# A transformer block on one core: routing weights that travel with the rows, and a combination cut into smaller pieces

## The chip, the core and the metric

The kernel runs on one core of one Trainium2 chip. A core has TensorE (PE, matrix products), VectorE (DVE), ScalarE (ACT) and GpSimd (POOL), and SyncE (SP), which here only issues transfers. Each works through its own list of instructions in order, and they hand work to each other by counting semaphores: an instruction that waits holds up all that stand behind it on its engine. SBUF is the memory on the chip, PSUM the one that TensorE writes its sums to. The metric is device microseconds of one execution.

## The reference

The input x is 4 x 1024 tokens of 128 numbers, in float32. Two sublayers follow each other, each as x + layernorm(f(layernorm(x))): attention with 8 heads and a bias by distance, and a mixture of experts.

```python
probs = softmax(xn @ router_w.T);  topk_p, topk_i = top_k(probs, 2)
rw = topk_p / sum(topk_p)                       # two weights a token
dispatch = the first 640 tokens of each of 8 experts
eout = (silu(xg @ rg) * (xg @ ru)) @ rd         # every expert on its tokens
routed = scatter_add(eout * w)
shared = silu(x @ sg) * (x @ su) @ sd           # for all tokens
x = x1 + layernorm(shared + routed)
```

## The kernel before

Tokens are handled in 4 batches of 8 tiles of 128 tokens, and at the end in 8 halves of 4 tiles (half n is batch n // 2). The kernel has four stages. Attention runs in 8 groups (a batch, four heads each), to about 665 us; beside it GpSimd and VectorE normalise the tokens, choose two experts for each and scatter the token rows to the experts' slots in DRAM (`scatter`). The shared expert of batches 0 and 1 follows, to about 741 us. Then come the 8 experts, to 834 us, and then the shared expert of batches 2 and 3 with the combination.

**The shared expert** (`shared` on each engine) takes 16 steps a batch; steps 0 to 31 are those of batches 2 and 3. In step k TensorE makes a gate and an up product in PSUM (and, in some steps, part of the down products of an earlier half). ScalarE applies silu to the gate (L1139); VectorE multiplies that by the up product, "product k" (L1934); ScalarE copies product k-1 to float16 (L1001); VectorE subtracts the copy to get the low part (L1925, "the low part of step k-1"). TensorE may be two steps ahead of VectorE, as the PSUM buffers are two. `store_sums` (ScalarE, L1147) copies a half's down products from PSUM.

**The experts** (`expert`): rows are loaded, transposed, split in a high and a low part (`rows_lo` on VectorE, L1971), and go through eight such steps (VectorE's L1988 and L1978). After the down products ScalarE copies the output to `eo` (`store_out`, L1203) and GpSimd scatters its rows to the tokens' two places in DRAM, `y_dram` (L947). The weights are not in it yet. `dst_of` holds the destinations, which travelled beside the rows in column D of `xfw`.

**The combination** of half n: SP loads the two rows of each token (`ye`); ScalarE weighs the first ones (`weigh`, L1238) and GpSimd the second ones (L964) and adds them (L966); GpSimd adds the shared sums (`join`, L973); VectorE makes mean and variance (`sum_statistics`, L2029, L2032, L2035); GpSimd takes the power -1/2 (L775); VectorE standardises (`sum_standardise`, L2042); GpSimd adds x1 (`add`, L980); SP stores.

The order is written by hand. Tables say at which of the 32 steps an engine does a piece of the combination, behind its own work of that step: `STATISTICS_AT` and `STANDARDISE_AT` for VectorE, `WEIGH_AT` and `CHOICE_AT` for ScalarE. GpSimd's order is the loop at L987 to L995. The last half is done by itself at the end of VectorE's list (L2062 on).

## Time and profile before

| | |
|---|---|
| time, median of 3 runs | 937.86 us (937.05 to 938.76) |
| the profiled execution | 937.76 us, of which 936.0 are its span |
| busy: PE, DVE, ACT, POOL | 840.2, 678.5, 591.9, 271.2 us |
| mean granted TensorE clock | 0.977 of full speed |

The span runs from the first to the last instruction of the profile. Busy shares are means over stages that have different limits, so a change to one stage is judged by that stage's own rows. In a timeline the bracket behind an instruction gives the idle time of its engine before it, and the engine that ended it. "x4" means four instructions of a kind in a row, told together.

### The profile page before, as it was taken

The numbers are of one execution on the slowest core, as the hardware profiler recorded it, in microseconds if no ns is written. First come the engines' busy times: TensorE is split into PE (matmuls) and PEld (weight loads), VectorE is DVE, ScalarE is ACT, GpSimd is POOL, SyncE is SP. The second block draws the span as 40 slices with busy tenths as digits, with TensorE's granted clock in tenths as the row PEclk, the third lists the DMA queues.
The fourth block names the chain that finished last, engine by engine and source line by source line (L and its number), as shares of the span: only waits on it lengthen the run. The fifth ranks groups of instructions, "written<-read, shape, count | busy, mean of one in ns | idle before, by whom it ended". The sixth has DMA issues, their size and how long they took to land.

```text
span 936.0 us, 17655 instructions
## 1 busy us (share of the span) xinstructions
PE 840.2 (90%) x6275; PEld 417.3 (45%) x6275; DVE 678.5 (72%) x1624; ACT 591.9 (63%) x866; POOL 271.2 (29%) x276
## 2 busy tenths in 40 slices
PE   4469799999999999999899999999879999998773
PEld 2124244335434434534343443444446677764433
DVE  7678776676687677588578758762577778876994
ACT  6976447856765775684676667546545677767651
POOL 7130241001322043150215133025233024444773
PEclk9789999999999999999999999999989999999997
DMA  6420740040040041013004004000201123304311
GB/s 183 111 96 1 190 129 23 2 91 2 1 113 1 2 99 39 2 32 82 4 7 117 1 2 112 3 5 13 70 5 34 51 79 116 106 29 119 99 35 35
DMA packets 55051, 52.38 MB, mean 56 GB/s; under 512 B 5833, under 2 KB 41552, under 8 KB 54970
## 3 DMA queue, kind: packets, MB, share of 16 engines
q1 hardware_dynamic: 51642, 46.59, 18.6%
q0 software_dynamic: 3328, 4.73, 1.6%
q8 instruction: 49, 0.80, 0.4%
q14 instruction: 32, 0.26, 0.1%
HBM read 20.72 MB, written 16.02 MB: 39 GB/s over the span
## 4 chain that ended last, share of the span: by engine, by line
PE 67%; DVE 15%; ACT 6%; issue 5%; DMA 2%; POOL 2%; SPq 1%; DVEq 0%; ACTq 0%; POOLq 0%
PE psX L1370 12%; PE psX L1321 11%; PE psS L1396 10%; PE psS L1397 10%; DVE mxh L1711 3%; PE psS L1447 3%; DVE probs L1925 3%; PE psS L1448 2%; PE psS L1449 2%; PE psS L1399 2%; PE psX L1447 2%; PE psX L1449 2%; PE psX L1448 2%; DVE V L1934 2%; PE psX L1324 1%
## 5 line engine op out<-in xcount | busy, mean ns | idle before, releaser
L1711 DVE TENSOR_REDUCE mxh<-psX 128x1 f32<-128x512 f32 x496 | 325.0, 687 | 109.6 <-PE psX L1324 68.4
L1057 ACT ACTIVATE probs<-psS 128x1024 f32<-128x1024 f32 x256 | 260.1, 1024 | 179.6 <-PE psS L1399 130.7
L1396 PE MATMUL psS<-Q,K 128*128 128x512 f16 x512 | 194.2, 379 | 3.2 <-issue 2.3
L1397 PE MATMUL psS<-Q,K 128*128 128x512 f16 x512 | 194.1, 379 | 0.0
L1321 PE MATMUL psX<-K,Q 128*128 128x512 f16 x496 | 180.7, 385 | 10.9 <-DVE mxh L1711 6.9
L1370 PE MATMUL psX<-probs,V 128*32 128x512 f32 x1024 | 137.2, 608 | 0.1
L1321 PEld LDWEIGHTS psX<-K,Q 128*128 128x128 f16 x496 | 46.3, 98 | 118.4 <-issue 63.2
L1399 PEld LDWEIGHTS psS<-devS,both_of 128*128 128x128 f16 x576 | 56.0, 97 | 68.3
L775 POOL TENSOR_TENSOR rstd<-vare,mhalf 128x4 f32<-128x4 f32 (+1 forms) x27 | 36.0, 1335 | 165.2 <-DVE vare L1594 153.5
L1396 PEld LDWEIGHTS psS<-Q,K 128*128 128x128 f16 x512 | 50.3, 98 | 60.7 <-ACT probs L1057 14.1
L860 POOL MEMSET Q<- 1x2048 f16 x12 | 21.6, 1798 | 183.8 <-PE psX L1292 183.5
L1399 PE MATMUL psS<-devS,both_of 128*128 128x84 f16 (+2 forms) x576 | 71.3, 197 | 0.0
L947 POOL DMA_INDIRECT y_dram<-K,dst_of x40 | 41.0, 1025 | 91.7 <-ACT K L1004 81.9
L1447 PE MATMUL psS<-xT,sw_hi 128*128 128x512 f16 x128 | 50.5, 395 | 18.5 <-DVE V L1934 14.2
L1324 PE MATMUL psX<-devM,flip 128*128 128x148 f16 x308 | 66.0, 214 | 0.0
L1934 DVE SCALAR_TENSOR_TENSOR V<-V,psS 128x512 f32<-128x512 f32 x64 | 43.6, 685 | 27.9 <-PE psS L1449 14.8
L1397 PEld LDWEIGHTS psS<-Q,K 128*128 128x128 f16 x512 | 49.9, 97 | 23.4
L1001 ACT ACTIVATE probs<-V 128x512 f16<-128x512 f32 x64 | 40.1, 626 | 26.9 <-DVE V L1934 26.6
L1139 ACT ACTIVATE V<-psS 128x512 f32<-128x512 f32 x64 | 37.5, 590 | 23.8 <-PE psS L1449 23.6
L889 POOL DMA_INDIRECT xg_dram<-xfw,slot x48 | 47.1, 982 | 18.3 <-issue 13.8
L1001 ACT ACTIVATE pair_hi<-psX 128x512 f16<-128x512 f32 x59 | 35.2, 596 | 27.2 <-PE psX L1292 27.0
L1925 DVE TENSOR_TENSOR probs<-V,probs 128x512 f16<-128x512 f32 x64 | 51.2, 801 | 0.6
(255 smaller groups left out, 1617.4 us busy)
## 6 DMA issues: line engine op xcount, KB each, us to landing
xs<-in_L_attn_x_dram SPq DMA_DIRECT2D x8, 512.0 KB, 5.0
Q<-Q SPq DMA_DIRECT2D x16, 256.0 KB, 4.1
K<-K SPq DMA_DIRECT2D x16, 256.0 KB, 4.5
Q<-QL SPq DMA_DIRECT2D x16, 256.0 KB, 4.8
K<-KL SPq DMA_DIRECT2D x16, 256.0 KB, 5.1
y_dram<-xfw SPq DMA_DIRECT2D x8, 512.0 KB, 6.3
xg_dram<-xfw SPq DMA_DIRECT2D x5, 528.0 KB, 5.6
K<-xg_dram SPq DMA_DIRECT2D x8, 330.0 KB, 3.0
```

What stands on the lines that cost most here:

```text
L1001: return nc.scalar.activation(dst, src, ACT.Copy)
L1057: nc.scalar.activation(probs[:, u % 8, :], psS[u % 2][:], ACT.Exp, scale=SCALE).then_inc(s_exp, 1)
L1321: last = mm(dst, Q1[:, hd, qt * P:(qt + 1) * P], K1[:, hd, h * HALF:(h + 1) * HALF], start=True, stop=not pieces)
L1324: last = mm(dst[:, a:z], flip[:], devM[:, hd, c:c + z - a], start=False, stop=True)
L1370: last = mm(psO[32 * g:32 * g + 32, 0:HALF], V[:, hg, t, g, :], probs[:, slot, (g % 2) * HALF:(g % 2 + 1) * HALF], start=(t == 0), stop=(t ...
L1396: mm(o, K1[:, hd, kt], Q1[:, hd, cols], start=True, stop=False)
L1397: last = mm(o, K2[:, hd, kt], Q2[:, hd, cols], start=False, stop=not pieces)
L1399: last = mm(o[:, x:z], both_of[of][:], devS[:, hd, c:c + z - x], start=False, stop=j == len(pieces) - 1)
L1447: mm(o, l_hi, r_hi, start=start, stop=False)
L1711: v.tensor_reduce(mxh[:, a, g * TH + qt % TH, h:h + 1], src, AX_X, ALU.max).then_inc(free, 1)
L1925: v.tensor_tensor(hS[:, hf, c, 1, :], ut[:, kk % 2, :], hS[:, hf, c, 0, :], ALU.subtract).then_inc(s_h, 1)
L1934: v.scalar_tensor_tensor(ut[:, k % 2, :], th[:, k % 2, :], HSCALE / WSCALE, psS[1][:, (k % 2) * HALF:(k % 2 + 1) * HALF], ALU.mult, ALU.mu ...
```

## The change

- GpSimd computes both weights of each token while it scatters the rows (`row_weights`, `last_weights`: e to the power of `gap`, plus one, to the power -1) and writes a row's weight in column D + 1 of `xfw`, beside its destination.
- In the experts' stage GpSimd takes the weights out of the loaded rows (`weights_of`) and multiplies an expert's output by them, ahead of its scatter. SP waits for these weights before it loads over the rows.
- ScalarE's choice (two sigmoids, each side of a table load), its weighing and GpSimd's weighing go, and VectorE's `kept`.
- VectorE gives the mean and variance as they are. GpSimd adds epsilon, takes the power and makes the shift, minus mean times rstd. ScalarE standardises (`sum_standardise`), four tiles in pieces of 2, 1 and 1 at three steps. The statistics too are cut in three pieces at three steps.
- The last half is done in two pairs of tiles. VectorE reads its shared sums straight from PSUM, where the second pair has a bank of its own; each pair is stored by itself.

```diff
-            sp.wait_ge(s_dstl, 2 * i + par + 1)
+            sp.wait_ge(s_wtof, 2 * i + par + 1)
...
+    def row_weights(b):
+        done = 3 * b
+        steps = ((wexp[:], const[:, 0, :], gap[:, bass.ds(b * T, T)], ALU.pow),
+                 (wrec[:], wexp[:], ones32[:, 0:T], ALU.add),
+                 (wrec[:], wrec[:], const[:, 1, :], ALU.pow))
+        pool.wait_ge(s_sel, b + 1)
+        hold(pool, s_ppass)
+        for i, (o, x, y, op) in enumerate(steps):
+            pl.tensor_tensor(o, x, y, op).then_inc(s_pw, 1)
+            pool.wait_ge(s_pw, done + i + 1)
+            hold(pool, s_ppass)
     def scatter(b):
         power(B + 3 * b + 2)
+        row_weights(b)
         pool.wait_ge(s_xf, b + 1)
         pool.wait_ge(s_slot, b + 1)
         hold(pool, s_ppass)
         for k in range(2):
             own = dstf[:, k, bass.ds(b * T, T)]
             pl.tensor_tensor(xfw[:, :, D], own, ones32[:, 0:T], ALU.mult).then_inc(s_mark, 1)
-            pool.wait_ge(s_mark, 2 * b + k + 1)
+            pl.tensor_tensor(xfw[:, :, D + 1], wrec[:], (ones32[:, 0:T], wexp[:])[k], ALU.mult).then_inc(s_mark, 1)
+            pool.wait_ge(s_mark, 4 * b + 2 * k + 2)
...
+    def weights_of(e):
+        pool.wait_ge(s_dstl, e + 1)
+        pl.tensor_tensor(wt_of[:, e % 2, :], xg[:, e % 2, :, D + 1], ones32[:, 0:ST], ALU.mult).then_inc(s_wtof, 1)
+        pool.wait_ge(s_wtof, e + 1)
+    weights_of(0)
     for e in range(E):
-        pool.wait_ge(s_dstl, e + 1)
+        if e + 1 < E:
+            weights_of(e + 1)
         pool.wait_ge(s_ec, e + 1)
+        rows = eo[:, e % 2, :, :]
+        pl.tensor_tensor(rows, rows, wt_of[:, e % 2, :, None].broadcast_to([P, ST, D]), ALU.mult).then_inc(s_eow, 1)
+        pool.wait_ge(s_eow, e + 1)
...
-    def weigh(n):
+    def pair_sum(n):
         b, hf = divmod(n, NH)
         tiles = slice(hf * TH, (hf + 1) * TH)
-        pool.wait_ge(s_wts, 1)
         pool.wait_ge(s_y[n], 32)
         first, second = (y[:, tiles, :] for y in ye[b])
-        w = wts[:, 1, b * T + hf * TH:b * T + (hf + 1) * TH, None].broadcast_to([P, TH, D])
-        cc.then(pl.tensor_tensor(second, second, w, ALU.mult))
-        pool.wait_ge(s_yw, n + 1)
         cc.then(pl.tensor_tensor(first, first, second, ALU.add))
     def join(n):
...
         pool.wait_ge(s_fin, n + 1)
     def half_power(n):
-        power(4 * B + 3 + n, slice(n % NH * TH, (n % NH + 1) * TH))
-    weigh(0)
+        tiles = slice(n % NH * TH, (n % NH + 1) * TH)
+        pool.wait_ge(s_mv, n + 1)
+        cc.then(pl.tensor_tensor(vare[:, tiles], mv[:, tiles, 1], epsilon[:, tiles], ALU.add))
+        pl.tensor_tensor(rstd[:, tiles], vare[:, tiles], mhalf[:, tiles], ALU.pow).then_inc(s_rstd, 1)
+        pool.wait_ge(s_rstd, 4 * B + 3 + n + 1)
+        cc.then(pl.tensor_tensor(shift[:, tiles], mv[:, tiles, 0], rstd[:, tiles], ALU.mult))
+        pl.tensor_tensor(shift[:, tiles], shift[:, tiles], minus[:, tiles], ALU.mult).then_inc(s_shift, 1)
+    def final_power(q, tiles):
+        pool.wait_ge(s_var, 4 * B + 3 + q + 1)
+        pl.tensor_tensor(rstd[:, tiles], vare[:, tiles], mhalf[:, tiles], ALU.pow).then_inc(s_rstd, 1)
+    cc.then(pl.memset(epsilon[:], LN_EPS))
+    cc.then(pl.memset(minus[:], -1.0))
+    final = NH * B - 1
+    pair_sum(0)
     join(0)
-    for n in range(NH * B - 1):
-        weigh(n + 1)
+    for n in range(final):
+        if n + 1 < final:
+            pair_sum(n + 1)
         half_power(n)
-        if n + 1 < NH * B - 1:
+        if n + 1 == final - 1:
+            pair_sum(final)
+        if n + 1 < final:
             join(n + 1)
+        else:
+            final_power(0, slice(TH, TH + TH // 2))
         add(n)
-    half_power(NH * B - 1)
+    final_power(1, slice(TH + TH // 2, T))
...
+    def sum_standardise(n, tiles=range(TH)):
         b, hf = divmod(n, NH)
-        act.wait_ge(s_wts, 1)
-        act.wait_ge(s_y[n], 32)
-        for t in range(hf * TH, (hf + 1) * TH):
-            row = ye[b][0][:, t, :]
-            last = nc.scalar.activation(row, row, ACT.Copy, scale=wts[:, 0, b * T + t:b * T + t + 1])
-        last.then_inc(s_yw, 1)
-    def choice():
-        act.wait_ge(s_sel, B + 1)
-        for k, sign in enumerate((-1.0, 1.0)):
-            last = nc.scalar.activation(wts[:, k, :], gap[:], ACT.Sigmoid, scale=sign)
-        last.then_inc(s_sig, 1)
+        if tiles[0] == 0:
+            act.wait_ge(s_shift, n + 1)
+        for t in (hf * TH + i for i in tiles):
+            last = nc.scalar.activation(fin[b][:, t, :], ye[b][0][:, t, :], ACT.Identity, bias=shift[:, t:t + 1],
+                                        scale=rstd[:, t:t + 1])
+        if tiles[-1] == TH - 1:
+            last.then_inc(s_std, 1)
     late_hooks = [{SUMS_AT: [lambda: store_out(E - 1, 1)]},
                   {STORE_AT: [lambda: store_sums(2, 0)], CS + STORE_AT: [lambda: store_sums(2, 1)]}]
-    late_hooks[0][CHOICE_AT] = [choice]
-    for n, k in enumerate(WEIGH_AT):
-        late_hooks[k // (2 * CS)].setdefault(k % (2 * CS), []).append(lambda n=n: weigh(n))
+    for n, at in enumerate(STANDARDISE_AT):
+        for i, tiles in enumerate((range(0, 2), range(2, 3), range(3, 4))):
+            k = at + i
+            late_hooks[k // (2 * CS)].setdefault(k % (2 * CS), []).append(
+                lambda n=n, tiles=tiles: sum_standardise(n, tiles))
     for b in range(2, B):
         shared(b, late_hooks[b - 2])
     store_sums(3, 0)
-    store_sums(3, 1)
+    for n in range(len(STANDARDISE_AT), NH * B - 1):
+        sum_standardise(n)
...
+            if (b, hf) == (B - 1, NH - 1) and t >= TH // 2:
+                o = psM[:, (t - TH // 2) * P:(t - TH // 2 + 1) * P]
...
-    down(3, 1)
+    down(3, 1, 0, TH * CS // 2).then_inc(s_dn, 1)
+    down(3, 1, TH * CS // 2)
...
+    def sum_statistics(n, piece):
         tiles = range(n % NH * TH, (n % NH + 1) * TH)
         rows = sums(n)
-        dve.wait_ge(s_sum, n + 1)
-        for i, t in enumerate(tiles):
-            cf.mark(v.bn_stats(bst[:, t, :], rows[:, i, :]))
+        if piece == 0:
+            dve.wait_ge(s_sum, n + 1)
+        if piece < 2:
+            for i in range(piece * TH // 2, (piece + 1) * TH // 2):
+                cf.mark(v.bn_stats(bst[:, tiles[i], :], rows[:, i, :]))
+        else:
+            cf.wait()
+            for t in tiles:
+                last = v.bn_aggr(mv[:, t, :], bst[:, t, :])
+                if t < tiles[-1]:
+                    cf.mark(last)
+            last.then_inc(s_mv, 1)
...
+    def final_sums(q):
+        rows, src = ye[B - 1][0], (psO[:, HALF:HALF + TH * P // 2], psM[:, 0:TH * P // 2])[q]
+        if q == 0:
+            dve.wait_ge(s_pc, FINAL_PC)
+        dve.wait_ge(s_dn, final + q + 1)
+        cf.then(v.scalar_tensor_tensor(rows[:, pair(q), :], src.rearrange("p (t d) -> p t d", t=TH // 2),
+                                       1.0 / (WSCALE * HSCALE), rows[:, pair(q), :], ALU.mult, ALU.add))
+        for t in range(pair(q).start, pair(q).stop):
+            cf.mark(v.bn_stats(bst[:, t, :], rows[:, t, :]))
         cf.wait()
-        for t in tiles:
+        for t in range(pair(q).start, pair(q).stop):
             cf.mark(v.bn_aggr(mv[:, t, :], bst[:, t, :]))
         cf.wait()
-        t = slice(tiles.start, tiles.stop)
-        v.tensor_scalar(vare[:, t], mv[:, t, 1], LN_EPS, None, ALU.add).then_inc(s_var, 1)
-    def sum_standardise(n):
-        b, hf = divmod(n, NH)
-        rows = sums(n)
-        dve.wait_ge(s_rstd, 4 * B + 3 + n + 1)
-        for i, t in enumerate(range(hf * TH, (hf + 1) * TH)):
-            last = v.tensor_scalar(fin[b][:, t, :], rows[:, i, :], mv[:, t, 0:1], rstd[:, t:t + 1],
-                                   ALU.subtract, ALU.mult)
-            if i < TH - 1:
-                cf.mark(last)
-            else:
-                last.then_inc(s_std, 1)
-    def choice():
-        dve.wait_ge(s_sig, 1)
-        v.tensor_tensor(wts[:], wts[:], kept[:], ALU.mult).then_inc(s_wts, 1)
-    combine = {CHOICE_AT: [choice]}
-    for n, k in enumerate(STANDARDISE_AT):
-        combine.setdefault(k, []).append(lambda n=n: sum_standardise(n))
-    for n, k in enumerate(STATISTICS_AT):
-        combine.setdefault(k, []).append(lambda n=n: sum_statistics(n))
-    for b in range(2, B):
-        shared(b, {k - (b - 2) * 2 * CS: steps for k, steps in combine.items() if k // (2 * CS) == b - 2})
-    final = NH * B - 1
-    sum_standardise(final - 2)
-    sum_statistics(final - 1)
-    sum_standardise(final - 1)
-    dve.wait_ge(s_pc, 2 * NH * B)
-    dve.wait_ge(s_shc, final + 1)
-    v.tensor_tensor(sums(final), sums(final), shf_of(final), ALU.add).then_inc(s_sum, 1)
-    sum_statistics(final)
-    sum_standardise(final)
-    dve.wait_ge(s_std, final + 1)
-    tiles = slice(T - TH, T)
-    v.tensor_tensor(fin[B - 1][:, tiles, :], fin[B - 1][:, tiles, :], x1[:, B * T - TH:, :],
-                    ALU.add).then_inc(s_fin, 1)
-N_CST_IND = 6 + 2 + 4
+        v.tensor_scalar(vare[:, pair(q)], mv[:, pair(q), 1], LN_EPS, None, ALU.add).then_inc(s_var, 1)
+    def final_standardise(q):
+        dve.wait_ge(s_rstd, 4 * B + 3 + final + q + 1)
+        for t in range(pair(q).start, pair(q).stop):
+            cf.mark(v.tensor_scalar(fin[B - 1][:, t, :], ye[B - 1][0][:, t, :], mv[:, t, 0:1], rstd[:, t:t + 1],
+                                    ALU.subtract, ALU.mult))
+        cf.wait()
+    def final_add(q):
+        rows = slice((B - 1) * T + pair(q).start, (B - 1) * T + pair(q).stop)
+        v.tensor_tensor(fin[B - 1][:, pair(q), :], fin[B - 1][:, pair(q), :], x1[:, rows, :], ALU.add).then_inc(s_fin, 1)
+    final_sums(0)
+    final_standardise(0)
+    final_sums(1)
+    dve.wait_ge(s_fin, final)
+    final_add(0)
+    final_standardise(1)
+    final_add(1)
...
-CHOICE_AT = 7
 SPLIT_AT = (8, 10, 14)
-STATISTICS_AT = (12, 15, 18, 21, 24, 27)
-STANDARDISE_AT = (14, 17, 20, 23, 26)
-WEIGH_AT = (10, 12, 14, 16, 18, 21, 24, 27)
+STATISTICS_AT = (12, 15, 19, 22, 25, 29)
+STANDARDISE_AT = (16, 19, 23, 26, 29)
```

GpSimd's combination, before, from the pair sum of half 1 on (attn and attnT hold the rows of batch 0, Osb and xs those of batch 1, K the output):

```order
L966 TENSOR_TENSOR attn<-attn,attnT 128x512 [waits first_rows_weighted,gpsimd_combine_chain]
L775 TENSOR_TENSOR rstd<-vare,mhalf 128x4 [waits variance_ready,gpsimd_combine_chain]
L973 TENSOR_TENSOR attn<-attn,xT 128x512 [waits rstd_ready,shared_copied]
L980 TENSOR_TENSOR K<-K,x 128x512 [waits sums_standardised,sums_ready]
L964 TENSOR_TENSOR xs<-xs,wts 128x512 [waits token_rows_loaded2,weights_ready,output_ready]
L966 TENSOR_TENSOR Osb<-Osb,xs 128x512 [waits first_rows_weighted,gpsimd_combine_chain]
L775 TENSOR_TENSOR rstd<-vare,mhalf 128x4 [waits variance_ready,gpsimd_combine_chain]
L973 TENSOR_TENSOR Osb<-Osb,xT 128x512 [waits rstd_ready,shared_copied]
```

and now:

```order
L1013 TENSOR_TENSOR attn<-attn,attnT 128x512 [waits token_rows_loaded1,sums_ready]
L1034 TENSOR_TENSOR vare<-mv,epsilon 128x4 [waits sum_moments_ready,gpsimd_combine_chain]
L1035 TENSOR_TENSOR rstd<-vare,mhalf 128x4 [waits gpsimd_combine_chain]
L1037 TENSOR_TENSOR shift<-mv,rstd 128x4 [waits rstd_ready]
L1038 TENSOR_TENSOR shift<-shift,minus 128x4 [waits gpsimd_combine_chain]
L1020 TENSOR_TENSOR attn<-attn,xT 128x512 [waits shared_copied]
L1027 TENSOR_TENSOR K<-K,x 128x512 [waits sums_standardised,sums_ready]
L1013 TENSOR_TENSOR Osb<-Osb,xs 128x512 [waits token_rows_loaded2,output_ready]
L1034 TENSOR_TENSOR vare<-mv,epsilon 128x4 [waits sum_moments_ready,gpsimd_combine_chain]
L1035 TENSOR_TENSOR rstd<-vare,mhalf 128x4 [waits gpsimd_combine_chain]
```

The weighing is gone from each half, and three operations of 4 columns stand around the power. The x1 addition of a half still stands between the join of the next half and the pair sum of the one after that, and waits for `sums_standardised`, which ScalarE now gives.

ScalarE in the last stage, before, from step 15 to step 18 (V and probs are the shared expert's buffers, Osb and attn the loaded rows, xT the stored sums):

```order
L1001 ACTIVATE probs<-V 128x512 [waits product_ready] x2
L1139 ACTIVATE V<-psS 128x512 [waits product_ready,gate_ready]
L1238 ACTIVATE Osb<-Osb,wts 128x128 [waits token_rows_loaded3,weights_ready]
L1238 ACTIVATE Osb<-Osb,wts 128x128 x3
L1139 ACTIVATE V<-psS 128x512 [waits product_ready,gate_ready]
L1001 ACTIVATE probs<-V 128x512 [waits product_ready]
L1004 ACTIVATE xT<-psX 128x512 [waits shared_down_ready]
L1139 ACTIVATE V<-psS 128x512 [waits product_ready,gate_ready]
L1001 ACTIVATE probs<-V 128x512 [waits product_ready]
```

and now, where K is the standardised output:

```order
L1066 ACTIVATE probs<-V 128x512 [waits product_ready] x2
L1204 ACTIVATE V<-psS 128x512 [waits product_ready,gate_ready]
L1301 ACTIVATE K<-attn,shift,rstd 128x128 [waits sum_shift_ready]
L1301 ACTIVATE K<-attn,shift,rstd 128x128
L1204 ACTIVATE V<-psS 128x512 [waits product_ready,gate_ready]
L1066 ACTIVATE probs<-V 128x512 [waits product_ready]
L1069 ACTIVATE xT<-psX 128x512 [waits shared_down_ready]
L1301 ACTIVATE K<-attn,shift,rstd 128x128
L1204 ACTIVATE V<-psS 128x512 [waits product_ready,gate_ready]
L1066 ACTIVATE probs<-V 128x512 [waits product_ready]
L1301 ACTIVATE K<-attn,shift,rstd 128x128
```

The weighing of rows stood behind a wait for their load; the standardisation of half 0 stands in three steps, and its last tile, behind the copy of step 17, is the one that gives `sums_standardised`. VectorE's statistics of half 1 begin in step 15, ahead of that copy's product:

```order
L1997 SCALAR_TENSOR_TENSOR V<-V,psS 128x512 [waits hidden_ready,up_ready,silu_ready]
L1988 TENSOR_TENSOR probs<-V,probs 128x512 [waits hidden_hi_ready]
L2094 BN_STATS bst<-attn 128x6 [waits sums_ready]
L2094 BN_STATS bst<-attn 128x6
L1988 TENSOR_TENSOR probs<-V,probs 128x512 [waits hidden_hi_ready]
L1997 SCALAR_TENSOR_TENSOR V<-V,psS 128x512 [waits hidden_ready,up_ready,silu_ready]
L2094 BN_STATS bst<-attn 128x6 x2
L1997 SCALAR_TENSOR_TENSOR V<-V,psS 128x512 [waits hidden_ready,up_ready,silu_ready]
L1988 TENSOR_TENSOR probs<-V,probs 128x512 [waits hidden_hi_ready]
L2098 BN_AGGR mv<-bst 128x2 [waits vector_combine_chain]
```

The first row there is product 15. The statistics, which wait for the join (`sums_ready`), stand ahead of products 16 and 17.

## Rows read from the trace of the kernel before

**Rows 1.** Busy time by stretch, as the first line names the columns
```profile
core 0: us, PE busy (x) PEld busy (x) DVE busy (x) ACT busy (x) POOL busy (x), PEclk, DMA share, GB/s
741.00:834.00 93.00, 88.16 (x933) 67.25 (x932) 72.62 (x154) 68.03 (x155) 32.50 (x32) 1.00 0.30 92
863.00:936.00 73.00, 45.87 (x445) 28.91 (x443) 59.35 (x148) 32.26 (x72) 44.75 (x36) 0.91 0.23 66
898.00:902.00 4.00, 3.02 (x15) 1.36 (x14) 3.93 (x12) 1.38 (x4) 3.67 (x4) 0.61 0.25 70
```

**Rows 2.** Waits, 863 to 936 us: us in total, times, longest
```profile
POOL K L980 <- DVE K L2042: 10.1, 7, 1.7
```

**Rows 3.** Timeline of GpSimd, one period: start, us, line, operation, [idle before]
```profile
877.14 1.28 POOL L973 TENSOR_TENSOR Osb<-Osb,xT 128x512 f32<-128x512 f32 x1 [0.18 <-POOL rstd L775]
880.14 1.27 POOL L980 TENSOR_TENSOR K<-K,x 128x512 f32<-128x512 f32 x1 [1.72 <-DVE K L2042]
881.49 1.37 POOL L964 TENSOR_TENSOR xs<-xs,wts 128x512 f32<-128x512 f32 x1
882.94 1.26 POOL L966 TENSOR_TENSOR Osb<-Osb,xs 128x512 f32<-128x512 f32 x1
884.37 1.02 POOL L775 TENSOR_TENSOR rstd<-vare,mhalf 128x4 f32<-128x4 f32 x1 [0.17 <-DVE vare L2035]
885.57 1.27 POOL L973 TENSOR_TENSOR Osb<-Osb,xT 128x512 f32<-128x512 f32 x1 [0.18 <-POOL rstd L775]
```

**Rows 4.** Timeline of VectorE, the same period
```profile
878.89 1.11 DVE L2042 TENSOR_SCALAR K<-attn,mv,rstd 128x128 f32<-128x128 f32 x4
...
881.88 0.86 DVE L2029 BATCH_NORM_STATS2 bst<-Osb 128x6 f32<-128x128 f32 x4
882.78 0.38 DVE L2032 BATCH_NORM_AGGREGATE mv<-bst 128x2 f32<-128x6 f32 x4
...
884.74 0.68 DVE L1925 TENSOR_TENSOR probs<-V,probs 128x512 f16<-128x512 f32 x1
885.55 0.69 DVE L1934 SCALAR_TENSOR_TENSOR V<-V,psS 128x512 f32<-128x512 f32 x1
886.15 1.24 DVE L1925 TENSOR_TENSOR probs<-V,probs 128x512 f16<-128x512 f32 x1
```

**Rows 5.** Timeline of ScalarE, 877 to 880 us
```profile
877.25 0.58 ACT L1004 ACTIVATE xT<-psX 128x512 f32<-128x512 f32 x1
877.73 0.59 ACT L1139 ACTIVATE V<-psS 128x512 f32<-128x512 f32 x1
878.21 0.63 ACT L1001 ACTIVATE probs<-V 128x512 f16<-128x512 f32 x1
878.73 1.27 ACT L1238 ACTIVATE Q<-Q,wts 128x128 f32<-128x128 f32 x4
```

**Rows 6.** Timeline of GpSimd, last expert's scatter and first sums
```profile
847.79 0.97 POOL L947 DMA_INDIRECT y_dram<-K,dst_of  x1 [9.23 <-ACT K L1004]
...
859.92 1.03 POOL L964 TENSOR_TENSOR attnT<-attnT,wts 128x512 f32<-128x512 f32 x1 [6.05 <-DMA attnT<-y_dram]
...
862.62 1.61 POOL L973 TENSOR_TENSOR attn<-attn,xT 128x512 f32<-128x512 f32 x1
```

**Rows 7.** Chain that ended last, in expert 2: start, us, engine, tile, line
```profile
775.70 0.51 DVE probs L1978
...
778.16 0.83 DVE K L1971
```

**Rows 8.** Timeline of ScalarE, an expert's output copied
```profile
774.14 0.70 ACT L1004 ACTIVATE K<-psX 128x640 f32<-128x640 f32 x1 [1.03 <-PE psX L1449]
```

**Rows 9.** Timeline of GpSimd, a small operation of batch 3
```profile
672.25 0.21 POOL L870 TENSOR_TENSOR xfw<-dstf,ones 128x4 f32<-128x4 f32 x1 [14.05 <-DVE slot L1829]
```

**Rows 10.** Timeline of ScalarE and VectorE, the end
```profile
921.35 0.60 ACT L1004 ACTIVATE xT<-psX 128x512 f32<-128x512 f32 x1 [5.13 <-PE psX L1449]
...
928.30 0.69 DVE L2073 TENSOR_TENSOR K<-K,x 128x512 f32<-128x512 f32 x1
```

65 lines of the change are left out of this document (48 added, 17 removed).

## The prediction

> **What bounds the kernel now.** I read the busy time by stage first [rows 1]. In the experts' stage (741 to 834 us) TensorE is busy 88 of 93 us. In the last stage (863 to 936) it is busy 46 of 73 us and VectorE 59: there TensorE waits for VectorE. The waits come second: in that stage GpSimd waits seven times, up to 1.7 us, for VectorE's standardisation before it can add x1 [rows 2]. The timelines of GpSimd and VectorE over one half then show what each half costs. Call the end of the addition of half n's shared sums, L973, "join n". Join 2 ends at 878.42 and join 3 at 886.84: 8.42 us [rows 3]. That period can be summed from one in-order loop: after join 2 VectorE finishes an operation that GpSimd held up (0.5) and standardises half 1 (1.1) [rows 4]; GpSimd then does, in order, the x1 addition 1.27, the weighing 1.37, the pair sum 1.26, the power 1.02, the join 1.27, with some 0.7 of hand-overs between them [rows 3]. Together 8.5, against 8.42 measured. So the last stage goes at the pace of GpSimd's queue plus what it waits for after each join, and I build the changed kernel's time from the same loop.
>
> **The loop after the change.** Let S be what GpSimd does between "half n-1 is standardised" and join n+1. The weighing goes (1.37 and a hand-over); three small operations come (variance plus epsilon, mean times rstd, sign), 0.21 each [rows 9], with a hand-over of 0.18 each, since each waits for the one ahead of it. S = three large ones 3 x 1.27, the power 1.02, three small 0.6, hand-overs 1.0: 6.4 us. It was 6.2 plus hand-overs 0.7, 6.9, without the part that VectorE does. So S shrinks by only 0.5.
>
> Let R be the time from join n to "half n-1 is standardised". Before, VectorE had it 1.6 us after the join. Now ScalarE does it in three pieces, tied to its steps of the shared expert, and VectorE stands at the first piece of half n's statistics until join n. No step behind that place goes on before the join, and ScalarE's later pieces need steps behind it. The places decide:
> - Half 2's statistics begin at step 19; half 1's last tile is in ScalarE's step 21, behind the copy of product 20. After the join: 0.1 to wake, two statistics 0.43, product 20 0.60 [rows 4], copy and tile 0.53 + 0.32 with hand-overs [rows 5]: R = 2.15.
> - Half 1 at 15, half 0 ends at 18: product 16 comes 1.9 after the join (statistics 0.53, the low part of step 15, product 16), and from there ScalarE does copy 16, a store of sums, a tile, a gate, copy 17 and a tile, 0.53 + 0.58 + 0.32 + 0.5 + 0.53 + 0.32 [rows 5]: R = 4.75.
> - Half 3 at 22, half 2 ends at 25 behind product 24, which comes 2.9 after the join (two pieces of statistics, two products, one low part); copy, store and tile make R = 4.45.
> - Half 4 at 25, half 3 ends at 28 behind product 27: the same without the store, R = 3.85.
>
> For the first period GpSimd waits for VectorE's moments of half 0 (three statistics pieces 0.43 + 0.43 + 0.38 and two steps of 1.41 [rows 4], 4.2), then the four small operations 2.3 and a join 1.3: 7.8. Joins 0 to 5 thus take 7.8 + (4.75 + 2.15 + 4.45 + 3.85) + 4 x 6.4 = 48.6 us. VectorE's own work in these periods, three or four steps at 1.41, 1.24 of statistics and about 1 of hold-ups, is 6.5 to 8 us each. It fits inside, so taking the standardisation off VectorE (1.1 a half), and the variance step, buys nothing here: GpSimd is late next.
>
> From join 5 to the end: half 4's x1 addition, pair sum, the four small operations of half 5, pair sum 7, join 6: 2.3 + 1.35 + 1.35 + 2.3 + 1.35 + 1.3 plus 0.6 of hold-ups = 10.6. Then half 6: VectorE's statistics 1.4, GpSimd's four small ones 2.3, ScalarE's four tiles 1.4 and the x1 addition 1.4, to 17.1; beside them the first two tiles of half 7. The second pair of tiles ends the kernel: its variance step comes at 17.4, power 1.0, two tiles standardised 0.55, added 0.43, with hand-overs to 20.1. The early half of TensorE's last products and the direct reading of its sums are hidden here: before, ScalarE waited 5.13 us for TensorE's last products [rows 10]; now those are given out in the 5 us from the last low part (5.4 after join 5), and half 6's statistics end at 12.0. Join 0 to the end: 48.6 + 20.1 = 68.7, with 0.8 for VectorE's operations that get in between GpSimd's (each 0.3 to 0.5): 69.5 us. Before, join 0 ended at 864.23 [rows 6] and VectorE's last operation at 928.99 [rows 10]: 64.8. **+4.7.**
>
> **When join 0 comes.** The scatter of the last expert begins at 847.79 and the rows are back at 859.92 [rows 6]. The new multiplication stands ahead of the scatter: 640 columns with a broadcast weight; 512 take 1.03 [rows 6], so 1.25, plus hand-over and a possible wait for VectorE, 1.5. Join 0 then needs a pair sum and a join, 2.6, not 4.3 from 859.92 to 864.23: -1.7. Net -0.2. The two table loads, the sigmoids and ScalarE's wait for the first rows go, but they were never ahead of join 0: VectorE now stands there instead, at step 12.
>
> **The experts.** GpSimd multiplies an expert's output (1.25 us) right after ScalarE's copy, which ends at 774.84 [rows 8], so from about 774.95 to 776.2. At 775.70 VectorE subtracts two SBUF operands, and this, up to the rows of the next expert at 778.16, is on the chain that ended last [rows 7]. In the last stage the same kind of subtraction beside a GpSimd addition took 1.24 and not 0.68, ending 0.55 after the addition did (887.39 and 886.84) [rows 3, 4]. Here it would end at 776.57, not 776.21: 0.35 late, in seven experts (the eighth falls in the shared stage): **+2.4**. Bounds: 0, if the chain takes it up elsewhere, and 7 x 1.25 = 8.8, if VectorE waits for the whole operation each time. I take 2.4, as the starts are read from the rows.
>
> The Trainium skill (SBUF — State Buffer, "Who interferes with whom") says that a VectorE instruction with two SBUF inputs and a GpSimd instruction that reads SBUF exclude each other for the whole of whichever came first. The trace agrees (1.24 against 0.68). By that rule the sum is as above; if the two engines shared the port without waiting, it would be 2.4 lower.
>
> **Edits at nothing.** Three operations (two powers) a batch make the weights, behind the choice of experts. GpSimd then waits for the slots, 14.05 us in batch 3's first half [rows 9], and the three take 2.6. In the second half the two powers run beside VectorE's steps: 0 to 1 us, taken as 0, since TensorE paces that stretch. A second 0.2 us mark for each scatter: the expert rows are loaded while TensorE still has batch 1's steps. SP waits for the weights of expert e, not only for its destinations; GpSimd reads them after the scatter two experts back, and what SP then loads is used two experts on. The copies of `kept` and two start-up constants are under 0.2 us each, beside waits. The last store is half as large: -0.2.
>
> **Sum.** -0.2 + 4.7 + 2.4 - 0.2 = +6.7. The profiled execution took 937.76 us (span 936.0, 1.8 around it), 0.1 from the median 937.86. So 944.5 us.
>
> **Rivals.**
> 1. VectorE's relief sets the pace. If GpSimd's loop were not late, a half would take VectorE's sum, 3 x 1.41 + 1.24 + some 0.4 of hold-up a step = 6.7 us and not 8.42: -1.7 in each of 6 halves, and with -0.2 for join 0, +2.4 for the experts and -0.2 for the store 929.5. VectorE is busy 59 of 73 us, which speaks for it [rows 1]; against it, the 1.7 us wait in every period [rows 2] shows that the loop closes through GpSimd, and ScalarE's pieces lie behind the join.
> 2. The clock. From 898 to 902 us TensorE's granted clock was 0.61 of full speed (2.4 GHz), so mostly its lower level, 1.2 GHz, in a stretch where it waits for VectorE, busy 3.93 of the 4 us [rows 1]. If the waits of 2 to 4 us at each join bring that on in most periods, a step with its down products takes twice its 2.2 us and TensorE is late: about 1 us in each of 5 periods, 949.5. Against it: TensorE waits in the whole stage before the change too, and the clock of the stage is 0.91 [rows 1].
> 3. No hold-up in the experts (-2.4), small operations at half their price and shorter hand-overs (0.6 in each of 6 loops, -3.6): 938.5, no change.
>
> **Chances.** Forecast 0.62 (its own range 941 to 948), rival 1 0.13, rival 2 0.15, rival 3 0.10. A measurement tells 0.2%, 1.9 us, from no change. Rival 1 gives faster 0.13; rival 3 gives same 0.09; the rest is slower, 0.78. The range goes from 937 (rival 3 inside, rival 1 out) to 950 (rival 2 inside).
>
> **What would show it.** VectorE idle 2 to 4 us before the first statistics of each half, released by GpSimd's join; joins 7.8, 11.2, 8.6, 10.9 and 10.3 us apart; GpSimd waiting for ScalarE's tiles before each x1 addition; expert period 11.6 instead of 11.2 us, with one subtraction per expert near 0.85 us; no wait at 847 to 860 on ScalarE, one on VectorE at step 12. The forecast is wrong if the joins come 7 us apart or less, or if VectorE reaches a half's statistics after the join.

## The result, and the profile after

The changed kernel took 942.39 us (median; 940.60 to 944.73), the kernel before 937.63 (936.28 to 939.54) on the same chip: a ratio of 1.0052, 95% interval 1.0042 to 1.0062. It is slower by 0.5%, where 0.2% can be told from no change. The profiled execution took 942.36 us, its span 940.6; before 936.0. The 4.6 us between the two spans lie here:

| stretch | before | after | difference | forecast |
|---|---|---|---|---|
| up to the rows of the second expert (VectorE, L1971; now L2034) | 755.71 | 755.12 | -0.6 | 0 |
| from there six experts on | 67.25 | 70.01 | +2.8 | +2.1 |
| from there to the end of join 0 | 41.27 | 40.87 | -0.4 | +0.1 |
| join 0 to VectorE's last operation | 64.8 | 66.9 | +2.1 | +4.7 |
| from there to the end of the span | 7.0 | 7.7 | +0.7 | -0.2 |

The fourth stretch holds a loss and a gain. From join 0 to join 5 39.4 us became 47.9 (forecast 48.6), from join 5 to VectorE's last operation 25.3 became 19.0 (forecast 20.1).

The busy time of the two stages, with columns as in [rows 1]:

```profile
741.00:834.00 93.00, 86.73 (x917) 65.34 (x918) 72.99 (x148) 65.45 (x150) 43.51 (x45) 1.00 0.30 91
863.00:936.00 73.00, 46.78 (x427) 30.15 (x425) 39.17 (x113) 32.90 (x68) 43.78 (x52) 0.88 0.27 79
```

VectorE went from 59 to 39 busy us in the last stage, 20 us less, and the stage became longer. The waits of that stage say why (total, times, longest):

```profile
ACT K L1301 <- POOL shift L1038: 23.4, 7, 4.2
POOL K L1027 <- ACT K L1301: 19.3, 6, 4.8
DVE bst L2094 <- POOL Q L1020: 14.3, 3, 5.7
...
DVE bst L2094 <- POOL Osb L1020: 8.6, 2, 4.3
...
DVE bst L2094 <- POOL attn L1020: 7.3, 2, 5.2
```

The 10.1 us in which GpSimd waited for VectorE's standardisation [rows 2] have become 19.3 in which it waits for ScalarE's; ScalarE waits for GpSimd's shift, and VectorE for GpSimd's join. One period shows the loop. GpSimd, from join 1 to join 2, beside [rows 3]:

```profile
871.65 1.27 POOL L1020 TENSOR_TENSOR attn<-attn,xT 128x512 f32<-128x512 f32 x1
877.69 1.42 POOL L1027 TENSOR_TENSOR K<-K,x 128x512 f32<-128x512 f32 x1 [4.77 <-ACT K L1301]
879.18 1.59 POOL L1013 TENSOR_TENSOR Osb<-Osb,xs 128x512 f32<-128x512 f32 x1
880.86 0.20 POOL L1034 TENSOR_TENSOR vare<-mv,epsilon 128x4 f32<-128x4 f32 x1
881.14 1.02 POOL L1035 TENSOR_TENSOR rstd<-vare,mhalf 128x4 f32<-128x4 f32 x1
882.23 0.20 POOL L1037 TENSOR_TENSOR shift<-mv,rstd 128x4 f32<-128x4 f32 x1
882.51 0.20 POOL L1038 TENSOR_TENSOR shift<-shift,minus 128x4 f32<-128x4 f32 x1
882.66 1.26 POOL L1020 TENSOR_TENSOR Osb<-Osb,xT 128x512 f32<-128x512 f32 x1
```

VectorE in the same period [rows 4], where it stands at half 1's statistics until join 1, does its steps, and stands again at those of half 2:

```profile
872.96 0.49 DVE L2094 BATCH_NORM_STATS2 bst<-attn 128x6 f32<-128x128 f32 x2 [2.10 <-POOL attn L1020]
...
876.13 0.38 DVE L2098 BATCH_NORM_AGGREGATE mv<-bst 128x2 f32<-128x6 f32 x4
...
883.95 0.49 DVE L2094 BATCH_NORM_STATS2 bst<-Osb 128x6 f32<-128x128 f32 x2 [4.30 <-POOL Osb L1020]
```

And ScalarE's pieces of half 0 [rows 5], two tiles ahead of the join's end and two behind VectorE's products:

```profile
871.74 0.88 ACT L1301 ACTIVATE K<-attn,shift,rstd 128x128 f32<-128x128 f32 x2 [0.34 <-POOL shift L1038]
...
875.68 0.48 ACT L1301 ACTIVATE K<-attn,shift,rstd 128x128 f32<-128x128 f32 x1
...
877.06 0.49 ACT L1301 ACTIVATE K<-attn,shift,rstd 128x128 f32<-128x128 f32 x1
```

The shift was there at 871.7 and 1.6 us of work would have finished the half; it was finished at 877.55. The period is 11.00 us, where one of before was 8.42 [rows 3].

In the experts, expert 2: GpSimd's multiplication, VectorE's subtraction beside it (0.51 before) and the next expert's rows [rows 7, 8]:

```profile
774.89 1.26 POOL L995 TENSOR_TENSOR K<-K,wt_of 128x640 f32<-128x640 f32 x1 [1.08 <-ACT K L1069]
...
775.61 0.89 DVE L2041 TENSOR_TENSOR probs<-K,probs 128x320 f16<-128x320 f32 x1
...
778.46 0.82 DVE L2034 TENSOR_TENSOR K<-psX,K 128x640 f16<-128x640 f32 x1
```

At the last scatter and the first sums [rows 6]:

```profile
849.77 1.57 POOL L995 TENSOR_TENSOR K<-K,wt_of 128x640 f32<-128x640 f32 x1 [7.86 <-ACT K L1069]
852.13 1.01 POOL L998 DMA_INDIRECT y_dram<-K,dst_of  x1 [0.79 <-POOL K L995]
...
863.40 1.26 POOL L1013 TENSOR_TENSOR attn<-attn,attnT 128x512 f32<-128x512 f32 x1 [3.28 <-DMA attnT<-y_dram]
864.74 1.26 POOL L1020 TENSOR_TENSOR attn<-attn,xT 128x512 f32<-128x512 f32 x1
```

### The profile page after: what moved, and what is told of

It reads as the page before. It is cut to its first block, busy times and chain, and to the rows that moved or that the text cites. A ratio compares the mean times of both kernels' runs of the same rounds, so it can differ in the third digit from the quotient of the medians.

```text
span 940.6 us, 17665 instructions
## 1 busy us (share of the span) xinstructions
PE 845.1 (90%) x6275; PEld 421.0 (45%) x6275; DVE 662.3 (70%) x1586; ACT 590.0 (63%) x857; POOL 299.4 (32%) x335
## 4 chain that ended last, share of the span: by engine, by line
PE 66%; DVE 12%; ACT 7%; POOL 6%; issue 5%; DMA 2%; SPq 1%; DVEq 0%; POOLq 0%; ACTq 0%
PE psX L1431 12%; PE psX L1382 11%; PE psS L1457 10%; PE psS L1458 10%; DVE mxh L1776 3%; PE psS L1508 3%; PE psS L1510 2%; PE psS L1509 2%; PE psS L1460 2%; PE psX L1510 2%; PE psX L1508 2%; PE psX L1509 2%; PE psX L1385 1%; DVE probs L2041 1%; PE psX L1351 1%
## 5 line engine op out<-in xcount | busy, mean ns | idle before, releaser
L787 POOL TENSOR_TENSOR rstd<-vare,mhalf 128x8 f32<-128x8 f32 (+1 forms) x19 | 27.6, 1451 | 160.8 <-DVE vare L1659 150.7
L1508 PE MATMUL psS<-xT,sw_hi 128*128 128x512 f16 x128 | 50.3, 393 | 15.5 <-DVE V L1997 14.1
L1066 ACT ACTIVATE pair_hi<-psX 128x512 f16<-128x512 f32 x59 | 35.1, 596 | 27.2 <-PE psX L1353 27.0
L1508 PE MATMUL psX<-sw_hi,probs 128*128 128x128 f16 x256 | 47.2, 225 | 3.5 <-DVE probs L1988 3.5
L1509 PE MATMUL psS<-xT,sw_hi 128*128 128x512 f16 x128 | 50.3, 393 | 0.0
L1510 PE MATMUL psS<-xT,sw_lo 128*128 128x512 f16 x128 | 50.1, 391 | 0.0
```

The costliest lines, as they stand in the source:

```text
L1508: mm(o, l_hi, r_hi, start=start, stop=False)
L1509: mm(o, l_hi, r_lo, start=False, stop=False)
L1510: return mm(o, l_lo, r_hi, start=False, stop=stop)
```

## The experiments

Times are medians, ratios are to the kernel before on the same chip. The stretch from join 0 to VectorE's last operation is called the loop, the one from there to the end of the span the tail; both stand for each kernel in the table behind the experiments. A half's mean and variance are its moments.

### All of ScalarE's tiles ahead of the join

```diff
-STANDARDISE_AT = (16, 19, 23, 26, 29)
+STANDARDISE_AT = (15, 19, 22, 25, 29)
-for i, tiles in enumerate((range(0, 2), range(2, 3), range(3, 4))):
+for i, tiles in enumerate((range(0, 4),)):
```

> Only ScalarE's order changes: all four tiles of half n-1 are standardised in one go at the step at which VectorE stops for join n, ahead of the products that VectorE holds up, not in three pieces behind them. Theory (the loop closes through the place of ScalarE's last tile): the stretch from join n to the standardised half n-1 falls from 4.77, 2.61, 4.37 and 3.89 us to about 0.4 (four tiles, 1.65, begun 1.3 ahead of the join's end). Then a half needs about 6.9 to 7.2 us (moments 3.7 after the join, small operations 1.85, join 1.35), as the first period of the changed kernel does (6.92), and joins 0 to 5 take about 35 instead of 47.9: 942.4 - 13 = 929.5, at least below 934. Rival A (VectorE or a slow TensorE sets the pace of these periods, and GpSimd's wait for ScalarE only fills the time): joins stay 9 to 11 us apart, 940 to 943. Rival B (ScalarE, held at one place for the small operations, holds up its own steps): slower than 942.4.

Measured: 932.32 us, ratio 0.995 (0.9934 to 0.9966); the loop fell from 66.9 to 58.2. The theory holds against both rivals, though the gain is smaller than expected. GpSimd, joins 1 and 2 and what it waits for between them:

```profile
871.68 1.26 POOL L1020 TENSOR_TENSOR attn<-attn,xT 128x512 f32<-128x512 f32 x1
873.55 1.26 POOL L1027 TENSOR_TENSOR K<-K,x 128x512 f32<-128x512 f32 x1 [0.61 <-ACT K L1301]
...
877.98 0.20 POOL L1034 TENSOR_TENSOR vare<-mv,epsilon 128x4 f32<-128x4 f32 x1 [1.49 <-DVE mv L2098]
...
879.78 1.27 POOL L1020 TENSOR_TENSOR Osb<-Osb,xT 128x512 f32<-128x512 f32 x1
```

The wait for ScalarE is 0.61 instead of 4.77 us. But joins 0 to 5 took 41.0 us and not 35. The moments are late now: here they let GpSimd go on 5.0 after the join, not 3.7. VectorE's first subtraction after the join shows where that comes from:

```profile
873.96 1.40 DVE L1988 TENSOR_TENSOR probs<-V,probs 128x512 f16<-128x512 f32 x1 [0.50 <-ACT probs L1066]
```

It starts 0.5 late, as ScalarE's copy now stands behind its four tiles, and takes 1.40 instead of 0.68, as GpSimd's x1 addition now runs beside it. In the next period ScalarE came to its tiles late, having waited 2.23 for TensorE's product (the granted clock was 0.57 of full speed from 873 to 881 us, so mostly at the lower level, 1.2 GHz), and GpSimd waited 2.08. So ScalarE's tiles do hold up its own steps, as rival B has it, but by far less than they gain.

### The multiplication of an expert's output in two parts

```diff
-rows = eo[:, e % 2, :, :]
-pl.tensor_tensor(rows, rows, wt_of[:, e % 2, :, None]...)
-pool.wait_ge(s_eow, e + 1)
+for i, (t0, t1) in enumerate(((0, 3), (3, ST))):
+    rows = eo[:, e % 2, t0:t1, :]
+    pl.tensor_tensor(rows, rows, wt_of[:, e % 2, t0:t1, None]...)
+    pool.wait_ge(s_eow, 2 * e + i + 1)
```

> Only GpSimd's multiplication of an expert's output changes: two operations (three tiles, then two) with a hand-over between them, and not one. Theory (VectorE's first subtraction after it, 0.89 to 0.98 us and not 0.49, waits for the end of the whole operation): the first part ends at about the time at which that subtraction comes, so the subtraction takes 0.5 to 0.6, the expert period goes from 11.67 back to 11.2 or 11.3, and seven experts give back 2.5 to 3.3: 939 to 940. Rival A (the period grew because SP now waits for the weights as well, or because the two engines share bandwidth): 11.67 stays, 942.4. Rival B (the second part holds up the next subtraction instead): 942 to 943.

Measured: 940.46 us, ratio 1.0030 (1.0018 to 1.0043), 2.1 us less than the changed kernel's ratio of 1.0052 makes of the same base. GpSimd's two parts, VectorE's subtraction, and the rows of two experts in a row:

```profile
776.86 1.67 POOL L996 TENSOR_TENSOR K<-K,wt_of 128x384 f32<-128x384 f32 x2 [0.47 <-ACT K L1071]
...
777.57 0.49 DVE L2043 TENSOR_TENSOR probs<-K,probs 128x320 f16<-128x320 f32 x1
...
768.71 0.82 DVE L2036 TENSOR_TENSOR K<-psX,K 128x640 f16<-128x640 f32 x1
...
780.02 0.82 DVE L2036 TENSOR_TENSOR K<-psX,K 128x640 f16<-128x640 f32 x1
```

The subtraction is back at 0.49 to 0.55 and the period at 11.31 (six took 67.61, against 70.01). Now GpSimd waits: its two parts took 1.67 together, against 1.26 whole; 0.08 of that is the hand-over between them, the rest falls on the second part, which took 0.76 for 256 of the 640 columns. The same work in the same place cost six periods only 0.36 us once it was cut where VectorE wants to get in, so neither SP's wait for the weights nor shared bandwidth had lengthened them by more than that. By the Trainium skill (SBUF — State Buffer, "Who interferes with whom") the port pair that VectorE and GpSimd share is an exclusive lock, and the order of issue decides who blocks; the trace agrees in both directions, 0.89 for VectorE behind one long multiplication, and GpSimd's 0.4 longer when cut. The time fell by less than the 2.5 to 3.3 expected, as the cut costs where no subtraction stands beside it: the last scatter began 3.2 us after its output was copied, and 2.4 in the changed kernel.

### No multiplication

> GpSimd's multiplication of the experts' outputs is left out (the outputs are not weighted); the weights still travel and are read. Theory: the expert period falls from 11.67 to 11.2 (-3.3 in seven), and the last scatter begins 1.6 earlier, of which about 1.5 reaches join 0: 937 to 938. Rival (the period grew by SP's wait for the weights or by GpSimd's other new operation): the period stays 11.67 and only the last scatter gains: 940.7.

The multiplication and its wait are left out, so the outputs are not weighted. Measured: 937.75 us, ratio 1.0005 (0.9995 to 1.0015), 4.4 less than the changed kernel on the same base. Six expert periods took 67.26, as before (67.25), and the loop 67.0, as in the changed kernel. So the price of weighing in the experts is 4.4 us by the medians. The profiled executions place 3.4 of it: 2.75 in six periods of 0.46 each, and 0.7 from there to join 0 (40.2 against 40.9). About 1.5 was expected of the last scatter alone; it did begin 1.7 sooner behind the copied output, but the rows came back 12.8 us after it and not 11.3. The remaining 1.0 us lies in neither stretch, and the intervals of the two ratios leave room for it.

### The kernel before without GpSimd's multiplication in the last stage

```diff
-cc.then(pl.tensor_tensor(second, second, w, ALU.mult))
...
-dve.wait_ge(s_pc, 2 * NH * B)
+dve.wait_ge(s_pc, NH * B)
```

The second rows are not weighted here; the count that VectorE waits for follows.

> The kernel before, with GpSimd's multiplication of the second rows in the last stage left out (these rows are not weighted; ScalarE still weighs the first). Theory (the last stage of before goes at the pace of GpSimd's queue plus its wait for VectorE): 1.37 and a hand-over less in each period of 8.5 until VectorE's own sum of 6.7 to 7 is next: 1.4 less in 6 or 7 periods and 1.0 at join 0: 927 to 930. Rival (VectorE, busy 59 of 73 us, already sets the pace): only join 0 gains, 936 to 937.

Measured: 930.62 us, ratio 0.9921 (0.9900 to 0.9942); the loop 58.5 instead of 64.8, periods 7.55 instead of 8.42. GpSimd did set the pace of the last stage before, though the gain is a little under the 927 to 930 expected. A period fell by 0.87 and not by 1.37 and a hand-over, since two others took some of it up:

```profile
881.01 1.60 POOL L965 TENSOR_TENSOR Osb<-Osb,xs 128x512 f32<-128x512 f32 x1
883.02 1.02 POOL L775 TENSOR_TENSOR rstd<-vare,mhalf 128x4 f32<-128x4 f32 x1 [0.41 <-DVE vare L2034]
```

The pair sum takes 1.60 and not 1.26, and the power waits 0.41 for VectorE's variance (0.17 before [rows 3]).

### The first two edits together

> Both edits at once: all four tiles of half n-1 at the step at which VectorE stops for join n, and the multiplication of an expert's output in two operations. Theory (two separate terms, the one in the last stage, the other in the experts): they add up, 932.3 - 2 = 930 to 931, expert period 11.27 and joins 7.6 to 9.4 apart. Rival (the time won in the experts is taken up by a wait between the stages): 932, as with the first edit alone.

Measured: 930.59 us, ratio 0.9935 (0.9910 to 0.9960). On the same base the second edit adds 1.4 us to the first, where it gave 2.1 alone, and six expert periods took 67.65. The intervals of the two ratios overlap, so the addition rests on the periods more than on the times.

### Statistics in two steps

The aggregations follow the second pair of statistics in the same step.

```diff
-if piece < 2:
-    for i in range(piece * TH // 2, (piece + 1) * TH // 2):
-        cf.mark(v.bn_stats(...))
-else:
+for i in range(piece * TH // 2, (piece + 1) * TH // 2):
+    cf.mark(v.bn_stats(...))
+if piece == 1:
     cf.wait()
```

> As before it, and a half's statistics take two of VectorE's steps and not three (the four aggregations follow the second pair of statistics at once). Theory (with ScalarE's tiles ahead of the join, the moments are late next: they come 4.0 to 6.2 after the join, GpSimd waits about 1.0 to 1.5 for them in each period, and 1.75 of small operations and 1.35 of join follow): moments a step, 1.4, earlier; GpSimd's own queue (tiles 0.6, x1 addition 1.35, pair sum 1.7, small operations 1.75, join 1.35 = 6.75) is the bound then; about 1.0 in each of five or six periods: 924 to 926. Rival (VectorE's shared steps, held up by GpSimd's operations, set the pace in these periods): the moments come earlier but VectorE reaches the next half later than the join, 929 to 931.

Measured: 926.45 us, ratio 0.9887 (0.9867 to 0.9908): 1.1% faster than the kernel before, the fastest of all. Joins 0 to 5 take 35.5 us. GpSimd's queue, half 4:

```profile
891.40 1.26 POOL L1022 TENSOR_TENSOR Q<-Q,xT 128x512 f32<-128x512 f32 x1
893.27 1.27 POOL L1029 TENSOR_TENSOR K<-K,x 128x512 f32<-128x512 f32 x1 [0.61 <-ACT K L1303]
894.62 1.61 POOL L1015 TENSOR_TENSOR Q<-Q 128x512 f32<-128x512 f32 x1
896.31 0.20 POOL L1036 TENSOR_TENSOR vare<-mv,epsilon 128x4 f32<-128x4 f32 x1
```

The wait for the moments, which with all tiles ahead of the join was 1.49 us between joins 1 and 2 and 0.98 to 1.11 in the periods behind, is 0.41 between joins 1 and 2 and gone behind; what is left is GpSimd's own work and up to 0.65 for ScalarE.

### One store at the end

> As before it, but the last half goes out in one store at the end and not in two. From the last VectorE operation to the end of the span it was 7.7 us in every kernel with two stores, 7.0 in both with one. Theory A (one store more at the end costs this 0.7): the tail is 7.0 again, although the last store is twice as large. Theory B (the tail grew by something else of the change): the tail is 7.7 plus 0.2 to 0.6 for the larger store, 7.9 to 8.3.

The last half is stored once, when both pairs are done. Measured: 927.72 us, ratio 0.9894 (0.9870 to 0.9918), no change that these runs can tell. The tail is 7.7 us, so the second store is not what made it longer. The larger store did land later, 2.31 us after VectorE's last operation and not 1.85, and the tail did not grow by that either: the store is not what ends the span. The traces point to GpSimd. Its last operation, in the kernel before and in the changed one:

```profile
926.10 1.02 POOL L775 TENSOR_TENSOR rstd<-vare,mhalf 128x4 f32<-128x4 f32 x1 [0.55 <-DVE vare L2035]
...
930.95 0.85 POOL L1042 TENSOR_TENSOR rstd<-vare,mhalf 128x2 f32<-128x2 f32 x1 [0.17 <-DVE vare L2131]
```

From its end to the end of the span it is 8.9 us before (927.1 to 936.0) and 8.8 in the changed kernel (931.8 to 940.6). It is 8.8 or 8.9 in all eleven profiled executions, while the last store lands 4.7 to 5.9 us ahead of the end, and the other engines' last records stand behind one of GpSimd's in each. So the tail is that distance less what VectorE does behind GpSimd's last power: 1.9 us for four tiles, 1.1 for two. What GpSimd does in it the profile does not show, and no run moves it by itself.

### The first part of the change alone

VectorE standardises again as in the kernel before, at `STANDARDISE_AT` (14, 17, 20, 23, 26), a half's statistics stand in one step again, at `STATISTICS_AT` (12, 15, 18, 21, 24, 27), and the last half ends as there; the weights travel in the rows and GpSimd applies them to the experts' outputs.

> The first part of the change alone: the weights travel in the rows and GpSimd applies them to the experts' outputs; in the last stage VectorE standardises the sums, at the steps and in the pieces of the kernel before, and the last half ends as there. Theory (of the change's three parts this one takes 6 us off the last stage, and what is done by ScalarE behind the held-up steps puts 8 on again): join 0 at about 866 as in the changed kernel (865 to 867 by the chance of the clock), from it to VectorE's last operation 58.5 as in the kernel before without GpSimd's multiplication there (7.55 a half), and 7.0 to the end: 932 and 1.8 around it, 933 to 934.5, faster than both. Rival (the pieces and wider places were needed for the gain, VectorE paces the stage without them): 64 from join 0 to the end, 939 to 940.

Measured: 932.63 us, ratio 0.9936 (0.9913 to 0.9959). Both terms came as expected: the loop 58.8, the tail 7.0. A period, to be read beside the changed kernel's:

```profile
876.55 1.28 POOL L1017 TENSOR_TENSOR Osb<-Osb,xT 128x512 f32<-128x512 f32 x1 [0.18 <-POOL rstd L784]
879.55 1.27 POOL L1024 TENSOR_TENSOR K<-K,x 128x512 f32<-128x512 f32 x1 [1.72 <-DVE K L2065]
...
884.11 1.27 POOL L1017 TENSOR_TENSOR Osb<-Osb,xT 128x512 f32<-128x512 f32 x1 [0.18 <-POOL rstd L784]
```

So the travelling weights made the kernel faster, by 0.6%, though they cost the experts some 4 us. The other two parts together lost that and more, 8.1 us of the loop and 0.7 of the tail: up to join 5 they put 12.4 us on (35.4 became 47.9), behind it they take 4.3 off (23.4 became 19.0). They were not run apart from each other.

### ScalarE's pieces one step earlier

```diff
-STANDARDISE_AT = (16, 19, 23, 26, 29)
+STANDARDISE_AT = (15, 18, 22, 25, 28)
```

> The changed kernel with ScalarE's three pieces of each half one step of the shared expert earlier, nothing else. Theory (the time from a join to the standardised half before it, 4.77, 2.61, 4.37, 3.89, is the place of the last piece): each falls by about one step of VectorE, 1.4, so joins 0 to 5 take 4 to 6 less than 47.9, about a third to a half of what all tiles ahead of the join gave: 936 to 938.5. Rival (only a piece that stands wholly ahead of the held-up step helps, or what counts is the number of pieces): 941 to 942.5.

Measured: 939.44 us, ratio 1.0006 (0.9995 to 1.0017), 4.3 less than the changed kernel on the same base. GpSimd's waits at the first four x1 additions:

```profile
875.60 1.27 POOL L1027 TENSOR_TENSOR K<-K,x 128x512 f32<-128x512 f32 x1 [3.38 <-ACT K L1301]
...
884.30 1.61 POOL L1027 TENSOR_TENSOR K<-K,x 128x512 f32<-128x512 f32 x1 [2.61 <-ACT K L1301]
...
893.68 1.82 POOL L1027 TENSOR_TENSOR K<-K,x 128x512 f32<-128x512 f32 x1 [2.61 <-ACT K L1301]
...
902.92 1.82 POOL L1027 TENSOR_TENSOR K<-K,x 128x512 f32<-128x512 f32 x1 [2.61 <-ACT K L1301]
```

Three of the four fell by 1.3 to 1.8 us (from 4.77, 4.37 and 3.88), the second stayed at 2.61. Three now stand at that value, and ScalarE's rows for the second say what it is:

```profile
880.51 0.88 ACT L1301 ACTIVATE K<-attn,shift,rstd 128x128 f32<-128x128 f32 x2 [4.05 <-POOL shift L1038]
...
883.67 0.49 ACT L1301 ACTIVATE K<-attn,shift,rstd 128x128 f32<-128x128 f32 x1
```

Between the two it does two gates, two copies and a tile without a wait. So 2.61 is what is left of ScalarE's own row of work after the join, and a piece's place among held-up steps no longer counts there. The four together are 4.4 less, and joins 0 to 5 are 3.3 closer (44.6), since the first period, which has no such wait, took 7.27 and not 6.92 and the operations behind the waits took more. The rival, which expected 941 to 942.5, fails; the theory's 4 to 6 was too high, since it let each of the four fall.

### The kernels side by side

| kernel | time, us | six experts | joins 0 to 5 | loop | tail |
|---|---|---|---|---|---|
| before | 937.6 | 67.25 | 39.4 | 64.8 | 7.0 |
| before, no multiplication in the last stage | 930.6 | 67.2 | 35.1 | 58.5 | 7.0 |
| changed | 942.4 | 70.0 | 47.9 | 66.9 | 7.7 |
| no multiplication in the experts | 937.8 | 67.3 | 47.9 | 67.0 | 7.7 |
| multiplication in two parts | 940.5 | 67.6 | 48.1 | 67.1 | 7.7 |
| pieces a step earlier | 939.4 | 70.0 | 44.6 | 63.8 | 7.7 |
| all tiles ahead of the join | 932.3 | 70.0 | 41.0 | 58.2 | 7.7 |
| first part of the change alone | 932.6 | 70.0 | 35.4 | 58.8 | 7.0 |
| ahead, two parts | 930.6 | 67.7 | 39.1 | 56.8 | 7.7 |
| ahead, two parts, two steps | 926.5 | 67.6 | 35.5 | 52.4 | 7.7 |
| the same with one store | 927.7 | 67.6 | 36.1 | 52.9 | 7.7 |

Times are medians on several chips, on which the kernel before took 936.95 to 938.55; the other columns are of the profiled executions.

ScalarE's standardisation is thus no loss in itself. With its tiles ahead of the join and the statistics in two steps the loop is 6.4 us shorter than with the first part alone, and all of that lies behind join 5: 35.5 and 35.4 up to it, 16.9 and 23.4 from there on. VectorE's last step of the shared expert ends 5.2 us after join 5 in the one and 11.2 in the other. The two differ in the places of the statistics and in the last half too, so the 6.4 is not shown to be the standardisation's alone.

## Why the prediction was right, and where its terms were off

The direction and the mechanism of the loop are as predicted, the time within 2.2 us (944.5 against 942.4, inside the forecast's own range). The sum was 2.1 too high against the profiled execution (6.7 against 4.6). That it came so close is partly luck, as its terms were off both ways: the loop was 2.6 too dear, the experts and the tail 0.7 and 0.9 too cheap.

- **R, from a join to the standardised half before it.** Forecast 4.75, 2.15, 4.45, 3.85; measured 4.77, 2.61, 4.37, 3.88. The places decide: one experiment changes nothing else, another the places and the number of pieces. The second of the four came otherwise than forecast. It was summed from VectorE's held-up product 20, and ended with ScalarE's own row of gates, copies and tiles, which had no wait in it.
- **The periods.** Forecast 7.8, 11.2, 8.6, 10.9, 10.3; measured 6.92, 11.00, 9.24, 10.38, 10.32. The four behind the first add up to 40.9 against 41.0. S, from the x1 addition's start to the join's end, was 6.23, 6.63, 6.01 and 6.43 against 6.4: the small operations were cheaper, as their hand-over is 0.08 us and not 0.18 (which is the one behind the power in [rows 3]), and the x1 addition and the pair sum dearer (up to 1.81 and 1.60 against 1.27), beside VectorE's subtractions. Two errors cancelled.
- **The first period** was 0.9 too long in the forecast: the four small operations take 1.83 from start to join, not 2.3, and the moments came 3.7 after the join, not 4.2, as VectorE's two steps took 1.2 and 1.3 without the statistics, not 1.41.
- **The end.** From join 5 on 20.1 forecast, 19.0 measured; join 6 came 10.58 behind it (10.6 forecast), and the last pair went faster by 1.0. The 0.8 added for VectorE's operations that get in was not seen beyond what the periods hold. These three, 0.9, 1.0 and 0.8, make the loop's +4.7 a +2.1: this term was mis-sized most. That the new end is shorter than the old one (25.3 us) was in the sum.
- **The experts.** The subtraction was held up as forecast (0.85 forecast, 0.89 to 0.98 measured) and the period is 11.67 (11.6 forecast). The cost is 0.46 a period, not 0.35, as in five of seven experts the subtraction began 0.1 earlier within the multiplication and took 0.98. Two experiments show the cause, one by leaving the multiplication out, one by cutting it.
- **Join 0.** The last scatter began 1.6 later behind its multiplication (1.5 forecast), and the sums are 1.7 shorter, as forecast. What was not foreseen is -0.9 between the scatter and the loaded rows (12.1 before, 11.3 now); beside it, the issue of the second load took 1.71 us of SP's queue before and 0.50 now. In the kernel without the multiplication that issue took 0.50 too and the rows came after 12.8 us, so it cannot be the whole cause, which stays open. With the stage that began 0.6 earlier, join 0 came 1.8 later and not 2.2.
- **The last store.** Forecast -0.2, and the tail grew by 0.7. This step was wrong: it put the store on the path to the end, and the one-store run shows that it is not. The smaller store did land 0.5 sooner behind VectorE's last operation, but the span ends 8.8 to 8.9 us after GpSimd's last operation in every kernel, and VectorE's work behind that operation is 0.8 shorter. In the three kernels that end with a whole half the tail is 7.0, in the eight that end with two pairs 7.7, also with one store.
- **Edits at nothing.** The powers of batch 3 ran in a wait: GpSimd waited 5.80 for the slots behind them, where it had waited 14.05 [rows 9].

Of the rivals, the first (VectorE's relief sets the pace) fails: VectorE stands idle 2.1 to 5.7 us at each half's statistics, longer than the 2 to 4 forecast. The second (the clock): the granted clock in the last stage fell to 0.88, but the four periods behind the first add up as summed without it. The third has half a point, the cheap small operations, and not the other, the experts.

What the prediction didn't show is that its large terms belong to different parts of the change. It summed the going of the weighing, ScalarE's placing and the new end in one loop, where they came out as a small loss. The going of the weighing alone takes 6.0 us off the loop; the rest puts 8.1 on, 12.4 up to join 5 less 4.3 behind it, and 8.7 of the loop go again once ScalarE's tiles all stand ahead of the join.
